# A cross-window attention kernel: steps reordered at both ends, and x's high and low parts made for two tiles at a time

## The chip, the cores and the metric

One core of a Trainium2 chip runs the whole program. The metric is device time in microseconds (us) of one execution; a kernel is judged by the median of its runs.

## The reference, cut to what matters

`x` is 2 x 1024 x 256, `cond` 2 x 256, everything float32; 16 heads of 64.

```
q = x @ WQ + bq ; k = x @ WK + bk                    # per token, 1024 wide
ak = cond @ WK + bk ; av = cond @ WV + bv            # one more key and value per batch row
keys of token l   = [ak, k(l-1), k(l), k(l+1)]       # zeros beyond either end
values of token l = [av, k(l-1), k(l), k(l+1)]
alpha = softmax(q . keys / 8) over the four, per head
out = x + (sum alpha * values) @ WO + bo
```

## The kernel before

The 2048 tokens are 16 tiles of 128. Tile t lives in step t: TensorE makes its keys and queries, VectorE multiplies each query with three shifted keys and reduces (the scores), softmax runs between VectorE and ScalarE, then the three keys are weighted by alpha and added, the sum is transposed on TensorE ("turn"), split into a high and a low part and multiplied with WO ("project"). Every float32 matmul is three matmuls in float32r: high by high, low by high, high by low (`three`, L666 to L669). A high part is a copy on ScalarE, the low part a subtraction on VectorE or GpSimd.

The order on each engine is the order of the code; engines meet in semaphores only. What the prediction touches:

- TensorE starts with `CLEARS` filler matmuls on zeros (L830, L831), then `key_first` (L671), `key_second`, the queries of tile 0, the matrix `A` for the condition's scores (`make_a`), and a loop over steps i (L843). Step i asks for the last third of query i, turns tile i-2, projects, makes the next queries and key i+3. In step 2 it also makes the matrix `m` (`make_m`, L777), which carries the condition's values and the biases through WO. A query's three column ranges are written here q(t,0), q(t,1), q(t,2); they go into banks 0, 1, 2, each of which ScalarE first fills with the bias (`seed_q`, L345).
- ScalarE copies keys out of their two banks (`keep_key`, L335, (j,0) and (j,1)), seeds query banks and the output bank (`seed_out`, L374, which puts x there), weighs the last 14 of the 48 head blocks of a tile (`weigh`, L353: groups of 4, 4 and 6), makes high parts (`high`, L402; `high_x` for a group of four tiles of x, L329), transposed alphas (`keep_alpha`), the stack of alphas for the turn (`high_stack`), the exponential, and the copy of a finished tile to `y` (L493). In step 2 it copies `m` out of its bank (L503 to L507).
- VectorE does the products with the keys (L546), the reduction (L589), the small softmax steps to alpha (L617), and low parts (`low`, L548; `low_x` for a group of x, L569). For the last tile it weighs 32 head blocks itself (L650) and adds the three parts (L654, L657), since no later step covers GpSimd.
- GpSimd weighs the first 34 blocks of tiles 0 to 14 (L306) and adds (L310, L319).
- SyncE's queue carries loads, the shifted copies of the keys and the output. ScalarE's queue issues three small loads at the start.

x comes transposed in groups of four tiles, two groups deep. Group 0 is split for a fast start, group 1 is split while step 0 runs, groups 2 and 3 are split at the end of steps 4 and 8.

The output bank is one for all tiles but the last, which takes the bank of q(·,0) (`out_bank`, L163), so the seed of tile 14 waits until tile 13 has been copied to `y` (L382).

## Time and profile before

| what | value |
|---|---|
| runs | 196.2, 196.48, 355.71 us; median 196.48 |
| profiled execution | 197.57 us, its span 195.4 us |
| mean granted clock of TensorE | 0.982 |
| TensorE busy | 182.3 us, 93% of the span |
| VectorE | 162.5 us, 83% |
| ScalarE | 140.1 us, 72% |
| GpSimd | 147.6 us, 76% |
| chain that ended last | TensorE 77%, VectorE 13%, ScalarE 5%, issue 2% |

The span is what the profiler sees from the first to the last instruction; the profiled execution's own time is 2.2 us more. The chain follows the work back from the last instruction to what released each step. Idle time of an engine that releases nobody in time costs nothing, so the shares are read with each engine's waits beside them. A granted clock of 1 is the upper level of TensorE's clock (2.4 GHz), 0.5 the lower (1.2 GHz).

### The profile page before, as it was taken

The numbers are of one execution on the slowest core, as the hardware profiler recorded it, in microseconds if no ns is written. First come the engines' busy times: TensorE is split into PE (matmuls) and PEld (weight loads), VectorE is DVE, ScalarE is ACT, GpSimd is POOL, SyncE is SP. The second block draws the span as 40 slices with busy tenths as digits, with TensorE's granted clock in tenths as the row PEclk, the third lists the DMA queues.
The fourth block names the chain that finished last, engine by engine and source line by source line (L and its number), as shares of the span: only waits on it lengthen the run. The fifth ranks groups of instructions, "written<-read, shape, count | busy, mean of one in ns | idle before, by whom it ended". The sixth has DMA issues, their size and how long they took to land.

```text
span 195.4 us, 3595 instructions
## 1 busy us (share of the span) xinstructions
PE 182.3 (93%) x1145; PEld 165.5 (85%) x1145; DVE 162.5 (83%) x209; ACT 140.1 (72%) x440; POOL 147.6 (76%) x79
## 2 busy tenths in 40 slices
PE   7999999889999999999999999999999979696694
PEld 5799588778799999999999999999998968585684
DVE  0743988679849699999898999999999899999940
ACT  3764337557797698959696989687878887684950
POOL 2912009799983989999999999998999999998100
PEclk9999999978999999999999999999999999997999
DMA  5998867870648065614771707074708080000001
GB/s 159 422 412 225 263 245 231 307 216 3 180 143 238 5 187 164 198 47 140 207 213 38 215 28 223 24 215 134 220 28 239 2 241 3 27 2 27 30 0 54
DMA packets 11270, 29.09 MB, mean 149 GB/s; under 512 B 2706, under 2 KB 4755, under 8 KB 11124
## 3 DMA queue, kind: packets, MB, share of 16 engines
q1 hardware_dynamic: 10788, 27.81, 46.3%
q10 hardware_dynamic: 464, 1.06, 1.9%
q8 instruction: 9, 0.15, 0.3%
q14 instruction: 9, 0.07, 0.1%
HBM read 9.99 MB, written 2.10 MB: 62 GB/s over the span
## 4 chain that ended last, share of the span: by engine, by line
PE 77%; DVE 13%; ACT 5%; issue 2%; POOL 0%; ACTq 0%; DVEq 0%; POOLq 0%
PE bank L667 20%; PE bank L669 19%; PE bank L668 19%; PE bank L802 6%; DVE bank L589 5%; DVE qk L546 4%; PE bank L831 3%; ACT weighted L367 3%; PE bank L734 3%; DVE at_lo L552 2%; PE bank L758 2%; PE bank L784 2%; PE bank L825 1%; DVE inv L611 1%; ACT bank L351 1%
## 5 line engine op out<-in xcount | busy, mean ns | idle before, releaser
L306 POOL TENSOR_TENSOR weighted<-keys,alpha 128x2176 f32<-128x2176 f32 x15 | 59.5, 3969 | 13.7 <-DVE alpha L617 13.7
L546 DVE TENSOR_TENSOR qk<-bank,keys 128x1152 f32<-128x1152 f32 (+1 forms) x45 | 52.9, 1219 | 7.0 <-PE bank L669 5.8
L367 ACT ACTIVATE weighted<-keys,alpha 128x64 f32<-128x64 f32 x226 | 58.6, 339 | 0.0
L589 DVE TENSOR_REDUCE bank<-qk 128x48 f32<-128x3072 f32 x16 | 53.6, 3352 | 0.1
L667 PE MATMUL bank<-wo_hi,at_hi 128*128 128x256 f32 x128 | 37.9, 296 | 4.7 <-ACT bank L383 4.7
L319 POOL TENSOR_TENSOR weighted<-weighted 128x1024 f32<-128x1024 f32 x15 | 36.0, 2399 | 7.9 <-ACT weighted L367 7.3
L668 PE MATMUL bank<-wo_hi,at_lo 128*128 128x256 f32 x128 | 36.2, 283 | 0.0
L669 PE MATMUL bank<-wo_lo,at_hi 128*128 128x256 f32 x128 | 36.1, 282 | 0.0
L310 POOL TENSOR_TENSOR weighted<-weighted 128x1024 f32<-128x1024 f32 x15 | 36.1, 2404 | 0.0
L667 PE MATMUL bank<-wq_hi,xt_hi 128*128 128x384 f32 (+3 forms) x98 | 33.3, 340 | 1.7 <-ACT bank L351 1.6
L669 PE MATMUL bank<-wq_lo,xt_hi 128*128 128x384 f32 (+3 forms) x98 | 31.8, 325 | 0.0
L668 PE MATMUL bank<-wq_hi,xt_lo 128*128 128x384 f32 (+3 forms) x98 | 31.7, 323 | 0.0
L351 ACT ACTIVATE bank<-bias 128x384 f32<-128x384 f32 (+2 forms) x48 | 21.9, 458 | 13.0 <-DVE alpha L617 9.7
L667 PEld LDWEIGHTS bank<-wo_hi,at_hi 128*128 128x128 f32 x128 | 24.4, 191 | 5.9 <-issue 5.4
L667 PE MATMUL bank<-wk_hi,xt_hi 128*128 128x512 f32 x60 | 24.9, 415 | 0.0
L668 PEld LDWEIGHTS bank<-wo_hi,at_lo 128*128 128x128 f32 x128 | 24.5, 192 | 0.4
L669 PEld LDWEIGHTS bank<-wo_lo,at_hi 128*128 128x128 f32 x128 | 24.5, 191 | 0.0
L343 ACT ACTIVATE keys<-bank 128x512 f32<-128x512 f32 x32 | 18.9, 593 | 7.0 <-PE bank L669 7.0
L668 PE MATMUL bank<-wk_hi,xt_lo 128*128 128x512 f32 x60 | 23.8, 396 | 0.0
L669 PE MATMUL bank<-wk_lo,xt_hi 128*128 128x512 f32 x60 | 23.7, 395 | 0.0
L552 DVE TENSOR_TENSOR at_lo<-bank,at_hi 128x512 fp32r<-128x512 f32 x32 | 21.7, 681 | 0.8 <-ACT at_hi L406 0.8
L667 PEld LDWEIGHTS bank<-wq_hi,xt_hi 128*128 128x128 f32 x98 | 18.7, 191 | 3.4 <-ACT bank L351 2.7
(89 smaller groups left out, 280.4 us busy)
## 6 DMA issues: line engine op xcount, KB each, us to landing
keys<-keys SPq DMA_DIRECT2D x30, 448.0 KB, 4.3
x_raw<-in_x SPq DMA_DIRECT2D x4, 512.0 KB, 4.8
out<-y SPq DMA_DIRECT2D x16, 128.0 KB, 2.4
keys<-keys SPq DMA_DIRECT2D x30, 60.0 KB, 4.2
xt_raw<-in_xt SPq DMA_DIRECT2D x3, 512.0 KB, 5.7
keys<-in_wqt SPq DMA_DIRECT2D x1, 1028.0 KB, 9.6
weighted<-in_wk SPq DMA_DIRECT2D x2, 512.0 KB, 5.0
weighted<-in_wq SPq DMA_DIRECT2D x2, 512.0 KB, 6.6
```

Source lines behind the costliest of these rows:

```text
L306: pool.tensor_tensor(now.rearrange("p (h d) -> p h d", d=D), of.rearrange("p (h d) -> p h d", d=D), a, ALU.mult).then_inc(s_wm, 1)
L310: pool.tensor_tensor(weighted[:, t % 2, 0, :], weighted[:, t % 2, 0, :], weighted[:, t % 2, 1, :], ALU.add).then_inc(s_w01, 1)
L319: pool.tensor_tensor(weighted[:, t % 2, 0, :], weighted[:, t % 2, 0, :], weighted[:, t % 2, 2, :], ALU.add).then_inc(s_att, 1)
L343: act.activation(keys[:, j % RING, CENTRE, n * HALF:(n + 1) * HALF], k_ps[n][:, :], ACT.Copy).then_inc(s_ksb, 1)
L351: act.activation(q_ps[n][:, 0:c1 - c0], bias[:, c0:c1], ACT.Copy).then_inc(s_qbias, 1)
L367: ins = act.activation(weighted[:, t % 2, 2, c0:c0 + D], keys[:, t % RING, 2, c0:c0 + D], ACT.Copy, scale=alpha[:, t % 2, S0 + k:S0 + k + 1])
L546: dve.tensor_tensor(qk[:, :, c0:c1], q, keys[:, t % RING, :, c0:c1], ALU.mult).then_inc(s_qk, 1)
L552: dve.tensor_tensor(at_lo[:, t % 2, half, :], at_ps[n][:, :].rearrange("p (k t) -> p k t", t=P), at_hi[:, t % 2, half, :].bitcast(F32), AL ...
L589: dve.tensor_reduce(s[:, 1:, :], qk[:, :, :].rearrange("p s (h d) -> p s h d", d=D), AX_X, ALU.add).then_inc(s_score, 1)
L667: pe.matmul(out_ap, hi, w_hi, start=first, stop=False, skip_group_check=True)
L668: pe.matmul(out_ap, lo, w_hi, start=False, stop=False, skip_group_check=True)
L669: return pe.matmul(out_ap, hi, w_lo, start=False, stop=last, skip_group_check=True)
```

## The change

The computation stays the same. At the start there is one filler matmul less, and the first half of WK is loaded from ScalarE's queue, ahead of its small loads, in place of SyncE's. In step 1 ScalarE weighs tile 0's last ten blocks between the two copies of key 3. In step 2 TensorE makes key 5 behind q(3,1), no longer ahead of it. The high and low parts of groups 2 and 3 of x are made in halves of two tiles, at the end of steps 4, 6, 8 and 10 (`high_piece`, `low_piece`), and a key waits for its half only. At the end tile 14 gets a bank of its own for its output (that of q(·,1)), its seed and tile 15's come in step 15, TensorE projects tile 14 ahead of the last turn, VectorE makes tile 14's low parts between the two halves of its last products, and ScalarE makes tile 14's high parts ahead of the last tile's blocks.

```diff
--- before.py
+++ after.py
@@ -23,7 +23,7 @@
     CENTRE = 1
     RING = 4
     HALF = 512
-    CLEARS = 14
+    CLEARS = 13
     SCALE = float(D) ** -0.5
     SA = B * H
     GROUP = 4
@@ -161,7 +161,7 @@
         a_const = at_ps[1][:, AT + KC * SA:AT + (KC + 1) * SA]
 
         def out_bank(t):
-            return q_ps[0] if t == NT - 1 else out_ps
+            return {NT - 1: q_ps[0], NT - 2: q_ps[1]}.get(t, out_ps)
 
         def scores_of(t):
             base = SCORE + (t // TB) * H
@@ -194,8 +194,7 @@
                 sp.dma_start(x_raw[:, g % 2, :, :], x_groups[:, g * GROUP:(g + 1) * GROUP, :]).then_inc(s_x[g % 2], 16)
 
             sp.dma_start(xt_raw[:, 0, 0, :, :], xt_pieces[:, 0, :, :]).then_inc(s_xt0, 16)
-            for c in range(KC):
-                sp.dma_start(wk_raw[:, c, :], wk[c * P:(c + 1) * P, :]).then_inc(s_wk[c], 16)
+            sp.dma_start(wk_raw[:, 1, :], wk[P:2 * P, :]).then_inc(s_wk[1], 16)
             for c in range(KC):
                 sp.dma_start(wq_raw[:, c, :], wq[c * P:(c + 1) * P, :]).then_inc(s_wq[c], 16)
             sp.dma_start(bias[:, 0:E], row(bq).broadcast_to([P, E])).then_inc(s_bq, 16)
@@ -322,9 +321,18 @@
 
         @block.scalar
         def _(act):
+            act.dma_start(wk_raw[:, 0, :], wk[0:P, :]).then_inc(s_wk[0], 16)
             act.dma_start(col[:, :], cols).then_inc(s_col, 16)
             act.dma_start(nbk_row[:, :], row(bk)).then_inc(s_bkrow, 16)
             act.dma_start(bo_row[BO:BO + 1, :], row(bo)).then_inc(s_bo, 16)
+
+            def high_piece(m):
+
+                g = m // 2
+                act.wait_ge(s_xt[g % 2], 16 * (g // 2 + 1))
+                act.wait_ge(s_q, NQ * (2 * m - 6))
+                act.wait_ge(s_k, 2 * (2 * m - 6))
+                act.activation(xt_hi[:, g % 2, m % 2, :, :], xt_raw[:, g % 2, m % 2, :, :], ACT.Copy).then_inc(s_xthi, 1)
 
             def high_x(g):
                 act.wait_ge(s_xt[g % 2], 16 * (g // 2 + 1))
@@ -376,7 +384,7 @@
                 if t == 0:
                     act.wait_ge(s_msb, 2 * B)
                     act.wait_ge(s_mlo, B)
-                if t == NT - 1:
+                if t >= NT - 2:
                     act.wait_ge(s_qk, NQ * NT)
                 else:
                     after(act, s_y, t)
@@ -464,14 +472,14 @@
                     if i == 1:
                         act.wait_ge(s_abias, 1)
                     seed_q(i, 2)
+                if 0 <= i - 2 < NT - 1:
+                    keep_alpha(i - 2)
                 if i == NT:
                     high_stack(NT - 1)
-                if 0 <= i - 2 < NT - 1:
-                    keep_alpha(i - 2)
                 if i > 2 and i + 2 < NT:
                     keep_key(i + 2, 1)
-                weigh(i - 1, 0, 4)
                 if i < NT:
+                    weigh(i - 1, 0, 4)
                     high_stack(i - 1)
                 if i + 1 < NT:
                     seed_q(i + 1, 0)
@@ -483,20 +491,23 @@
                 if i <= 2:
                     high_wo(i - 1)
                     keep_key(i + 2, 0)
+                    if i == 1:
+                        weigh(0, 4, ACT_HEADS)
                     keep_key(i + 2, 1)
-                weigh(i - 1, 4, 8)
+                if i == NT:
+                    weigh(i - 1, 0, 4)
+                elif i != 1:
+                    weigh(i - 1, 4, 8)
                 if 0 <= i - 3 < NT:
                     t = i - 3
                     act.wait_ge(s_p2, t + 1)
                     if t >= 2:
                         act.wait_ge(s_out[t % 2], 16 * (t // 2))
                     act.activation(y[:, t % 2, :], out_bank(t)[:, 0:C], ACT.Copy).then_inc(s_y, 1)
-                if i == NT:
-                    seed_out(NT - 2)
-                    seed_out(NT - 1)
-                weigh(i - 1, 8, ACT_HEADS)
-                if i % GROUP == 0 and 2 <= i // GROUP + 1 < NG:
-                    high_x(i // GROUP + 1)
+                if i != 1:
+                    weigh(i - 1, 8, ACT_HEADS)
+                if i % 2 == 0 and 4 <= i // 2 + 2 < NT // 2:
+                    high_piece(i // 2 + 2)
                 if i == 2:
                     exponential(2)
                     act.wait_ge(s_m, 1)
@@ -507,6 +518,9 @@
                                            ACT.Copy).then_inc(s_msb, 1)
                 if 0 <= i - 2 < NT - 2:
                     seed_out(i - 2)
+                if i == NT - 1:
+                    seed_out(NT - 2)
+                    seed_out(NT - 1)
                 if i + 1 < NT:
                     seed_q(i + 1, 1)
                 if i < NT and i != 2:
@@ -565,6 +579,14 @@
                 for n, (c0, c1) in enumerate(QCOLS):
                     q = q_ps[n][:, 0:c1 - c0].unsqueeze(1).broadcast_to([P, 2, c1 - c0])
                     dve.tensor_tensor(qk[:, 0::2, c0:c1], q, keys[:, 0, 0::2, c0:c1], ALU.mult).then_inc(s_qk, 1)
+
+            def low_piece(m):
+                g = m // 2
+                dve.wait_ge(s_xthi, m - 1)
+                dve.wait_ge(s_q, NQ * (2 * m - 6))
+                dve.wait_ge(s_k, 2 * (2 * m - 6))
+                dve.tensor_tensor(xt_lo[:, g % 2, m % 2, :, :], xt_raw[:, g % 2, m % 2, :, :],
+                                  xt_hi[:, g % 2, m % 2, :, :].bitcast(F32), ALU.subtract).then_inc(s_xtlo, 1)
 
             def low_x(g):
                 dve.wait_ge(s_xthi, g + 1)
@@ -634,8 +656,8 @@
                             rows, at = slice(half * D, (half + 1) * D), 32 * b + A0 + half + 64 * (n // 2)
                             dve.tensor_tensor(by_v[rows, at:at + (EC - 1) * (VB + 2) + 1:VB + 2],
                                               at_ps[0][rows, b:b + (EC - 1) * B + 1:B], bvk[rows, :], ALU.add).then_inc(s_avd, 1)
-                if i % GROUP == 0 and 2 <= i // GROUP + 1 < NG:
-                    low_x(i // GROUP + 1)
+                if i % 2 == 0 and 4 <= i // 2 + 2 < NT // 2:
+                    low_piece(i // 2 + 2)
 
 
             t = NT - 1
@@ -648,6 +670,9 @@
                            for v, slot in ((weighted, t % 2), (keys, t % RING)))
                 a = alpha[:, t % 2, S0:S0 + 2 * H].rearrange("p (s h) -> p s h", h=H)[:, :, heads]
                 dve.tensor_tensor(now, of, a.unsqueeze(3).broadcast_to([P, 2, H // 2, D]), ALU.mult).then_inc(s_lastw, 1)
+                if n == 0:
+                    low(NT - 2, 0)
+                    low(NT - 2, 1)
             for n in range(2):
                 now = weighted[:, t % 2, :, n * HALF:(n + 1) * HALF]
                 dve.wait_ge(s_lastw, n + 1)
@@ -655,9 +680,6 @@
                 dve.wait_ge(s_last01, n + 1)
                 dve.wait_ge(s_lastatt, (n + 1) * H // 2)
                 dve.tensor_tensor(now[:, 0, :], now[:, 0, :], now[:, 2, :], ALU.add).then_inc(s_lastsum, 1)
-                if n == 0:
-                    low(NT - 2, 0)
-                    low(NT - 2, 1)
             low(NT - 1, 0)
             low(NT - 1, 1)
 
@@ -707,7 +729,7 @@
                 if j == 2:
                     pe.wait_ge(s_xthi, 1)
                     pe.wait_ge(s_xlo1, 1)
-                after(pe, s_xtlo, j // GROUP)
+                after(pe, s_xtlo, j // GROUP if j < 2 * GROUP else j // 2 - 2)
                 hi, lo = part(xt_hi, j), part(xt_lo, j)
                 for n in halves or (0, 1):
                     after(pe, s_ksb, 2 * (j - 1) + n + 1)
@@ -857,7 +879,7 @@
                     project(i - 3, 1)
                 if i + 1 < NT:
                     query(i + 1, 0)
-                if i > 1 and i + 3 < NT:
+                if i > 2 and i + 3 < NT:
                     key(i + 3)
                 if 1 <= i - 2 < NT - 2:
                     project(i - 2, 0)
@@ -865,13 +887,15 @@
                     turn_alpha(i - 1)
                 if i + 1 < NT:
                     query(i + 1, 1)
-
-
+                if i == 2:
+                    key(5)
+
+
+            project(NT - 2, 0)
+            project(NT - 2, 1)
             turn(NT - 1, 0)
             turn_alpha(NT - 1)
-            project(NT - 2, 0)
             turn(NT - 1, 1)
-            project(NT - 2, 1)
             project(NT - 1, 0)
             project(NT - 1, 1)
 
```

What moves, in the engines' own order (an index behind bank is its number: banks 0 to 2 are the query's, 3 and 4 the keys', 5 and 6 the turn's, 7 the output's; `weighted<-keys,alpha` is one head block weighed).

ScalarE, step 1, before: both copies of key 3, then ten blocks of tile 0, then the seed of q(2,1).

```order
L343 ACTIVATE keys<-bank3 128x512 [waits s_k,s_a]
L343 ACTIVATE keys<-bank4 128x512 [waits s_k,s_a]
L367 ACTIVATE weighted<-keys,alpha 128x64 [waits s_alpha]
L367 ACTIVATE weighted<-keys,alpha 128x64 x3
L367 ACTIVATE weighted<-keys,alpha 128x64 [waits s_alpha]
L367 ACTIVATE weighted<-keys,alpha 128x64 x5
L351 ACTIVATE bank1<-bias 128x384 [waits s_qk]
```

ScalarE, step 1, in the change:

```order
L351 ACTIVATE keys<-bank3 128x512 [waits s_k,s_a]
L375 ACTIVATE weighted<-keys,alpha 128x64 [waits s_alpha]
L375 ACTIVATE weighted<-keys,alpha 128x64 x9
L351 ACTIVATE keys<-bank4 128x512 [waits s_k,s_a]
L359 ACTIVATE bank1<-bias 128x384 [waits s_qk]
```

The copy of the second half of key 3 now stands behind the ten blocks, directly ahead of the seed.

TensorE, step 2, before: behind q(3,0) comes key 5, whose end is shown apart, ahead of the transposed stack of alphas and q(3,1).

```order
L667 MATMUL bank0<-wq_hi,xt_hi 128x384
L668 MATMUL bank0<-wq_hi,xt_lo 128x384
L669 MATMUL bank0<-wq_lo,xt_hi 128x384
L667 MATMUL bank3<-wk_hi,xt_hi 128x512 [waits s_ksb,s_xtlo]
L668 MATMUL bank3<-wk_hi,xt_lo 128x512
L669 MATMUL bank3<-wk_lo,xt_hi 128x512
```

```order
L669 MATMUL bank4<-wk_lo,xt_hi 128x512
L808 MATMUL bank6<-ident,stack 96x128 [waits s_lo1,s_stlo]
L667 MATMUL bank1<-wq_hi,xt_hi 128x384 [waits s_qbias]
L668 MATMUL bank1<-wq_hi,xt_lo 128x384
L669 MATMUL bank1<-wq_lo,xt_hi 128x384
L667 MATMUL bank1<-wq_hi,xt_hi 128x384
```

TensorE, step 2, in the change:

```order
L689 MATMUL bank0<-wq_hi,xt_hi 128x384
L690 MATMUL bank0<-wq_hi,xt_lo 128x384
L691 MATMUL bank0<-wq_lo,xt_hi 128x384
L830 MATMUL bank6<-ident,stack 96x128 [waits s_lo1,s_stlo]
L689 MATMUL bank1<-wq_hi,xt_hi 128x384 [waits s_qbias]
L690 MATMUL bank1<-wq_hi,xt_lo 128x384
L691 MATMUL bank1<-wq_lo,xt_hi 128x384
L689 MATMUL bank1<-wq_hi,xt_hi 128x384
L690 MATMUL bank1<-wq_hi,xt_lo 128x384
L691 MATMUL bank1<-wq_lo,xt_hi 128x384
L689 MATMUL bank3<-wk_hi,xt_hi 128x512 [waits s_ksb,s_xtlo]
L690 MATMUL bank3<-wk_hi,xt_lo 128x512
```

The stack and q(3,1), which waits for its seed, now follow q(3,0) directly; key 5 comes behind.

TensorE, the tail, before: the last turn's second half (bank 6) stands between the halves of tile 14's projection (bank 7).

```order
L669 MATMUL bank7<-wo_lo,at_hi 128x256
L802 MATMUL bank6<-ident,weighted 128x128 [waits s_altsb,s_lo1,s_lastsum]
L802 MATMUL bank6<-ident,weighted 128x128 x3
L667 MATMUL bank7<-wo_hi,at_hi 128x256 [waits s_lo1]
L668 MATMUL bank7<-wo_hi,at_lo 128x256
L669 MATMUL bank7<-wo_lo,at_hi 128x256
```

TensorE, the tail, in the change:

```order
L690 MATMUL bank1<-wo_hi,at_lo 128x256
L691 MATMUL bank1<-wo_lo,at_hi 128x256
L847 MATMUL bank1<-m_ext,alpha_t 128x256 [waits s_altsb]
L824 MATMUL bank5<-ident,weighted 128x128 [waits s_lo0,s_lastsum]
L824 MATMUL bank5<-ident,weighted 128x128 x3
L830 MATMUL bank6<-ident,stack 96x128 [waits s_lo1,s_stlo]
L824 MATMUL bank6<-ident,weighted 128x128 [waits s_altsb,s_lo1,s_lastsum]
L824 MATMUL bank6<-ident,weighted 128x128 x3
L689 MATMUL bank0<-wo_hi,at_hi 128x256 [waits s_seed,s_lo0]
```

Tile 14's projection (bank 1) ends with its closing matmul ahead of both halves of the last turn, and tile 15's (bank 0) follows the turn directly.

## Rows read from the trace of the kernel before

**Rows 1.** TensorE's timeline, 38 to 59 us: start, duration (us), engine, line, operation.
```profile
38.11 0.27 PE L808 MATMUL bank<-ident,stack 128*96 128x128 f32 x1
...
39.83 0.44 PE L667 MATMUL bank<-wq_hi,xt_hi 128*128 128x384 f32 x1 [1.45 <-ACT bank L351]
...
41.25 0.40 PE L667 MATMUL bank<-wq_hi,xt_hi 128*128 128x288 f32 x1
...
47.42 3.62 PE L784 MATMUL bank<-wo_raw,x_raw 128*128 128x256 f32 x16
...
52.74 0.40 PE L667 MATMUL bank<-wk_hi,xt_hi 128*128 128x512 f32 x1
...
55.53 0.27 PE L808 MATMUL bank<-ident,stack 128*96 128x128 f32 x1
...
56.69 0.30 PE L667 MATMUL bank<-wq_hi,xt_hi 128*128 128x288 f32 x1
...
57.49 1.03 PE L802 MATMUL bank<-ident,weighted 128*128 128x128 f32 x8
...
58.28 0.37 PE L667 MATMUL bank<-wo_hi,at_hi 128*128 128x256 f32 x1
```

**Rows 2.** TensorE's waits, 38 to 196 us: line, releaser; total us, times, longest.
```profile
PE bank L667 <- ACT bank L383: 4.7, 3, 2.3
```

**Rows 3.** VectorE's timeline, near 154 us.
```profile
154.43 2.22 DVE L546 TENSOR_TENSOR qk<-bank,keys 128x1152 f32<-128x1152 f32 x2 [0.43 <-PE bank L669]
```

**Rows 4.** TensorE's timeline, the start: the filler matmuls.
```profile
1.31 6.31 PE L831 MATMUL bank<-at_hi 128*128 128x512 f32 x14 [1.31 <-POOL at_hi L265]
```

**Rows 5.** ScalarE's timeline, the start: first high half of Wk.
```profile
5.79 1.06 ACT L415 ACTIVATE wk_hi<-weighted 128x1024 fp32r<-128x1024 f32 x1 [0.64 <-DMA weighted<-in_wk]
```

**Rows 6.** ScalarE's timeline, step 1.
```profile
36.42 0.60 ACT L343 ACTIVATE keys<-bank 128x512 f32<-128x512 f32 x1 [2.58 <-PE bank L669]
...
36.91 2.48 ACT L367 ACTIVATE weighted<-keys,alpha 128x64 f32<-128x64 f32 x10
```

**Rows 7.** GpSimd's timeline, tile 0's last sum.
```profile
39.54 2.37 POOL L319 TENSOR_TENSOR weighted<-weighted 128x1024 f32<-128x1024 f32 x1 [1.54 <-ACT weighted L367]
```

**Rows 8.** ScalarE's timeline, step 2: first copy of m, seed of q(3,1).
```profile
51.70 0.38 ACT L503 ACTIVATE m_ext<-bank 64x256 fp32r<-64x256 f32 x1 [0.91 <-PE bank L787]
...
54.08 0.48 ACT L351 ACTIVATE bank<-bias 128x384 f32<-128x384 f32 x1
```

**Rows 9.** Busy time by stretch: us, engines' busy us, TensorE's granted clock (PEclk), DMA.
```profile
42.00:44.50 2.50, 2.50 (x13) 2.48 (x12) 2.47 (x3) 1.39 (x5) 2.50 (x1) 0.50 0.53 141
...
178.50:181.00 2.50, 2.50 (x13) 2.27 (x12) 2.33 (x8) 0.62 (x4) 1.88 (x2) 0.50 0.00 0
```

**Rows 10.** TensorE's timeline, the tail.
```profile
180.33 1.66 PE L802 MATMUL bank<-ident,weighted 128*128 128x128 f32 x8
...
185.00 0.63 PE L802 MATMUL bank<-ident,weighted 128*128 128x128 f32 x4 [1.48 <-DVE at_lo L552]
...
187.70 0.66 PE L802 MATMUL bank<-ident,weighted 128*128 128x128 f32 x4 [0.34 <-DVE weighted L657]
...
188.11 0.37 PE L667 MATMUL bank<-wo_hi,at_hi 128*128 128x256 f32 x1
...
189.72 0.28 PE L667 MATMUL bank<-wo_hi,at_hi 128*128 128x256 f32 x1
```

**Rows 11.** VectorE's timeline, step 8: low part of a group of x.
```profile
114.15 1.22 DVE L573 TENSOR_TENSOR xt_lo<-xt_raw,xt_hi 128x1024 fp32r<-128x1024 f32 x1
```

**Rows 12.** GpSimd's product, all 15: min/median/max ns, first and last start.
```profile
L306 POOL TENSOR_TENSOR weighted<-keys,alpha x15: 3844/3847/4759, 29.3 to 171.5; 128x2176 f32<-128x2176 f32 x15
```

**Rows 13.** ScalarE's timeline, the tail: high copies, second products.
```profile
182.79 1.06 ACT L406 ACTIVATE at_hi<-bank 128x512 fp32r<-128x512 f32 x2
...
184.84 2.01 ACT L367 ACTIVATE weighted<-keys,alpha 128x64 f32<-128x64 f32 x8
```

**Rows 14.** VectorE's timeline, the tail: last low part.
```profile
189.03 0.69 DVE L552 TENSOR_TENSOR at_lo<-bank,at_hi 128x512 fp32r<-128x512 f32 x1 [0.78 <-ACT at_hi L406]
```

## Prediction

> **What bounds the kernel now.** I read the views in this order: the page's engine shares and chain, TensorE's waits, the timelines of both ends engine by engine, and the granted clock of the stretches behind the gaps. TensorE is busy 93% of the span, so the question is where it is not. From 38 us on, its waits come to five groups. One is the gap of 1.45 us at 39.83 [rows 1]; all others lie after 158 us, the largest being three gaps of 4.7 us in total for the seed of the output bank, the longest 2.3 us [rows 2]. In between, some 118 us, TensorE never waits: what is saved on VectorE, ScalarE or GpSimd there is worth nothing. The middle begins wherever the first 57 us let it. At 154.43 VectorE waits for TensorE a last time [rows 3] and then runs without a gap up to the last tile's alpha: three steps set by VectorE, and behind them a tail in which TensorE again has the last word. So the change is worth what it takes out of TensorE's time before the middle, plus what it takes out of the tail.
>
> **The start.** One of 14 filler matmuls goes; they take 6.31 us, 0.45 each [rows 4], at the lower of the two clock levels. The real matmuls follow the fillers at once, while the first high half of Wk was ready at 5.79 + 1.06 = 6.85 us [rows 5], 0.6 us earlier, and its load now starts earlier too. So the first real matmul comes 0.45 us sooner. If the fast clock arrives when it did before, the first 0.45 us of real work run at half rate and give back half, 0.22. I take 0.3, between 0.23 and 0.45. The outer bounds are 0 (the two loads share the way and come no earlier) and 0.64 (the clock rises early, the load decides, and all of ScalarE's idle time before that high half goes). On ScalarE's queue the bias, condition and column loads go behind the new load. Their readers are far off.
>
> **Steps 1 and 2.** Before, the ten products of tile 0 (2.48 us) stood behind the copy of key half (3,1), for which ScalarE sat idle 2.58 us, and the seed of q(2,1) stood behind the ten [rows 6]. Now the ten fill that idle time, and seed and exponential come 2.4 us earlier; alpha 1 and the seed of q(2,2) follow by as much and are in time. TensorE's new times, from its rows [rows 1], all at the fast clock:
> - at 38.11 turn_alpha and q(2,1) take 56.69 - 55.53 = 1.16, to 39.27; q(2,2) takes 57.49 - 56.69 = 0.80, to 40.07.
> - The turn of tile 0 waits for GpSimd's last sum. It stood idle 1.54 us for ScalarE's products and now starts at 38.00, ends at 40.37 [rows 7]. Turn at 40.4, taking 58.28 - 57.49 = 0.79, to 41.2. A new wait of 0.33.
> - key(4) takes 55.53 - 52.74 = 2.79, to 43.99. Then the matrix m and q(3,0) take 52.74 - 47.42 = 5.32, to 49.31.
> - Now the moved step. Before, key(5) stood here, and covered ScalarE while it copied m out and seeded. With key(5) moved behind q(3,1), TensorE asks at 49.34 for the seed of q(3,1). That seed ends 54.08 + 0.48 - 51.70 = 2.86 us after the first copy of m [rows 8], and that copy starts 51.70 - 47.42 = 4.28 after key(4), at 48.27. So the seed ends at 51.13, and TensorE stands idle for about **1.84 us**, where it had no gap at all.
> - q(3,1) (some 1.1) and key(5) (2.79) end at 55.1, where q(3,2) begins. Before: 56.69. Gain: **1.6 us**.
>
> In that 1.6 hides the clock. Behind the old gap the granted clock fell to 0.50 [rows 9], the lower level. The stretch from 41.25 to 47.42 (q(2,2), turn, key(4)) took 6.17 us where the same work at the fast clock takes 0.80 + 0.79 + 2.79 = 4.38 [rows 1]: a fall costs **1.79 us**. The idle time itself has grown: 1.45 and some 0.3 before, 0.33 and 1.84 now. If the clock falls behind the new gap too, the 1.6 becomes -0.2. What gaps do to the clock is seen in three: it fell after 1.45 and after 2.3 [rows 1, 2, 9], it held after the 1.48 at 185.00 (the next four transposes take 188.11 - 187.70 = 0.41, the fast rate) [rows 10]. A gap of 1.84 lies between the two that were followed by a fall, so a fall is likelier than not. The Trainium skill ("TensorE: Matmul & The Clock Gate", HAM oscillation) says that only pauses longer than any of these cost the fast clock. The fall after 1.45 us [rows 1, 9] speaks against it. By it the clock would hold, which is the second case below.
>
> **The pieces of x.** Two passes on VectorE of 1.22 us [rows 11], in steps 4 and 8, become four of about 0.6 in steps 4, 6, 8 and 10; ScalarE's high parts likewise. GpSimd's product ran 4.76 instead of 3.85 us beside such a pass [rows 12]; that now happens four times by some half. TensorE had no wait there even with the whole pass, so half of one costs **nothing**, and saves nothing. Without that cover each piece would cost its 0.6, at most 2.4 in all. The loads of x on SyncE's queue keep their places.
>
> **The tail.** Tile 14 gets a bank of its own. Before, the second half of its projection (189.72 - 188.11 = 1.61 us with its closing matmul) stood between the last turn, at 187.70, and the last tile's own projection, while TensorE had idled 1.48 us before 185.00 [rows 10]. Now both halves go ahead. The high copies of tile 14 can start when the first four transposes are through, 0.83 after 180.33, and end near 182.6; then come eight products of 2.01, a short copy to y, and eight more of 2.01, ending near 187.0 against 184.84 + 2.01 = 186.85 [rows 10, 13]. ScalarE gains nothing. The last turn stays where it was or slips by 0.2. TensorE, free at 185.00 - 1.48 = 183.52, needs about 1.5 + 1.61 for tile 14, and is done by 186.7. Gone: 1.61. Given back: 0.2 of slip, and 0.15 in which the second half of the last projection waits for its low part (before, that part was done at 189.03 + 0.69, just as the projection began [rows 10, 14]). I take **1.25**; bounds 0.4 (the last sum, now behind two low parts on VectorE, slips by 0.8) and 1.6.
>
> **Sum.** The profiled execution took 197.57 us, 1.09 above the median of 196.48. On it: -0.3 (start) - 1.6 + 1.79 (steps 1 and 2 with a fall) - 1.25 (tail) = -1.36, so 196.2; at the median **195.1**.
>
> **The rivals.**
> - *The clock behaves as before* (forecast, 0.5): a fall in both, or in neither, which gives the same, since without it steps 1 and 2 lose 1.79 - 1.6 = 0.19 either way. 195.1.
> - *The fast clock holds behind the new gap, after falling behind the old one* (0.27): 196.48 - 0.3 - 1.6 - 1.25 = 193.3. For it: the 1.48 us gap that had no fall. Against: the 1.45 us gap that had one.
> - *The gap moves and brings a fall that the timed runs did not have* (0.15, the slower side): the profiled run is 1.09 longer than the median, which is the order of one fall, so the timed runs may have kept the fast clock. Then 196.48 - 0.3 + 0.19 + 1.79 - 1.25 = 196.9. It decides by whether the 1.84 us at 49.3 to 51.1 are followed by a granted clock of 0.50.
> - *The tail does not do what its order says* (0.08): the last sum slips by as much as the projection gains. 195.1 + 1.25 = 196.3.
>
> The range is 193.0 to 197.0: the second case with the rest of the start's upper bound at its low end, the slower side at its high end. About 2% is what a measurement of this kernel can tell from no change. That is 3.93 us, so faster means below 192.55. Even the second case with the upper bounds of start and tail gives 193.3 - 0.34 - 0.35 = 192.6, so 0.06 is left for what lies outside the bounds. Slower means above 200.4, which needs a further fall and a lost tail: 0.04. Within: 0.90.
>
> **What would show it.** Start: first real matmul near 7.0 instead of 7.45. Steps 1 and 2: no gap near 39, one of about 0.3 before the first turn, one of about 1.8 with ScalarE's seed as releaser before q(3,1). Clock: a stretch of 0.50 behind it, or none. Middle: no wait of TensorE to about 158, as before. Tail: tile 14's projection without a gap behind tile 13's, the last turn near the products' end, 1.2 us less from there to the end. I am wrong if TensorE's gap in step 2 is much shorter than 1.8 us, if the pieces give it a wait in the middle, or if VectorE's changed order makes the last sum the end's limit.

## The result, and the profile after

The changed kernel took **196.81 us** at the median of 20 runs (194.6 to 211.14), the kernel before 196.94 in the same job. The forecast was 195.1, range 193.0 to 197.0. The profiled execution took 197.29 us, its span is 195.4 us as before. A run's time goes with its mean granted clock (before: 195.86 to 196.71 us at 1.00, around 198 at 0.982, around 201 at 0.974), so a ratio here counts only the runs within 1.5% of their kernel's fastest, and "at full clock" means the runs with a mean of 0.998 or more. The ratio (changed over before, 95% interval in brackets) is 0.9946 [0.9919, 0.9972], some 1.1 us less, well within the 2% that counts as the same. At full clock: **before 196.22** (mean of nine, from the jobs below), **changed 194.97** (mean of six), 1.25 less. The medians differ by 0.13 only; 14 of the changed kernel's 20 runs have a lower clock than that.

The start in the changed kernel's timeline (start, duration in us, engine, line, operation, idle time before it and its releaser), engine by engine; [rows 4, 5] are their answers of before:

```profile
1.31 5.21 PE L853 MATMUL bank<-at_hi 128*128 128x512 f32 x13 [1.31 <-POOL at_hi L264]
7.08 0.73 PE L699 MATMUL bank<-wk_hi,xt_hi 128*128 128x512 f32 x2 [0.56 <-ACT wk_hi L423]
10.31 0.73 PE L708 MATMUL bank<-wk_lo,xt_hi 128*128 128x512 f32 x2 [0.31 <-DVE wk_lo L539]
...
5.44 0.63 ACT L420 ACTIVATE xt_hi<-xt_raw 128x512 fp32r<-128x512 f32 x1 [1.45 <-DMA xt_raw<-in_xt]
5.98 2.10 ACT L423 ACTIVATE wk_hi<-weighted 128x1024 fp32r<-128x1024 f32 x2
...
7.06 3.20 DVE L539 TENSOR_TENSOR wk_lo<-weighted,wk_hi 128x1024 fp32r<-128x1024 f32 x2 [0.18 <-ACT wk_hi L423]
...
7.40 3.51 POOL L267 TENSOR_SCALAR nbk_row<-nbk_row 1x1024 f32<-1x1024 f32 x1 [5.90 <-DMA nbk_row<-in_bk]
```

The fillers end earlier, and TensorE waits: 0.56 us for the high half of Wk, 0.31 us for a low part. The moved load brought nothing forward. The first piece of x is at 5.44, ScalarE stood idle 1.45 us for it, and so the high half of Wk starts at 5.98, not before 5.79 [rows 5]. GpSimd's product of the bias row now lies beside VectorE's low parts of Wk.

Steps 1 and 2 on TensorE, against [rows 1], and the granted clock of stretches (length, TensorE's busy time and instructions, PEclk, DMA), against [rows 9]:

```profile
38.57 0.27 PE L830 MATMUL bank<-ident,stack 128*96 128x128 f32 x1
...
40.87 1.09 PE L824 MATMUL bank<-ident,weighted 128*128 128x128 f32 x8
...
51.93 0.44 PE L689 MATMUL bank<-wq_hi,xt_hi 128*128 128x384 f32 x1 [1.75 <-ACT bank L359]
...
53.09 0.42 PE L689 MATMUL bank<-wk_hi,xt_hi 128*128 128x512 f32 x1
...
57.43 0.29 PE L689 MATMUL bank<-wq_hi,xt_hi 128*128 128x288 f32 x1
...
58.22 1.04 PE L824 MATMUL bank<-ident,weighted 128*128 128x128 f32 x8
```
```profile
53.40:56.70 3.30, 3.30 (x9) 0.50 0.12 45
...
179.70:183.00 3.30, 2.95 (x14) 0.50 0.03 5
```

The gap of 1.45 us is gone; one of 1.75 stands before q(3,1), with ScalarE's seed as releaser. Behind it the clock fell to its lower level (0.50, 1.2 GHz): key(5) took 57.43 - 53.09 = 4.34 instead of 2.79, so this fall costs 1.55 us.

The tail: the last alpha (VectorE), the two halves of the last turn, the last copy to y (ScalarE), against [rows 10, 13]:

```profile
181.01 0.22 DVE L639 TENSOR_TENSOR alpha<-bank,inv 128x64 f32<-128x64 f32 x1
...
187.37 0.60 PE L824 MATMUL bank<-ident,weighted 128*128 128x128 f32 x4
...
188.91 0.63 PE L824 MATMUL bank<-ident,weighted 128*128 128x128 f32 x4 [0.83 <-ACT alpha_t L403]
...
192.78 0.38 ACT L506 ACTIVATE y<-bank 128x256 f32<-128x256 f32 x1 [2.33 <-PE bank L847]
```

TensorE has no wait left before the first half, but 0.83 us before the second, for ScalarE's copy of the last alpha. From the start of alpha to the start of the copy to y this took 192.78 - 181.01 = 11.77 us, with a stretch of 0.50 in it.

### The profile page after: what moved, and what is told of

It is laid out like the page before. It is cut to its first block, busy times and chain, and to the rows that moved or that the text cites. A ratio compares the mean times of both kernels' runs of the same rounds, so it can differ in the third digit from the quotient of the medians.

```text
span 195.4 us, 3601 instructions
## 1 busy us (share of the span) xinstructions
PE 181.7 (93%) x1144; PEld 163.8 (84%) x1144; DVE 163.3 (84%) x211; ACT 140.6 (72%) x442; POOL 146.4 (75%) x79
## 4 chain that ended last, share of the span: by engine, by line
PE 73%; DVE 18%; ACT 3%; DMA 2%; issue 2%; DVEq 0%; ACTq 0%
PE bank L689 21%; PE bank L691 20%; PE bank L690 19%; DVE bank L611 7%; PE bank L824 6%; DVE qk L560 5%; PE bank L756 3%; DMA xt_raw<-in_xt 2%; DVE at_lo L566 2%; PE bank L780 2%; DVE wk_lo L539 2%; PE bank L830 1%; PE bank L847 1%; ACT m_ext L517 1%; DVE top L622 1%
## 5 line engine op out<-in xcount | busy, mean ns | idle before, releaser
L689 PE MATMUL bank<-wo_hi,at_hi 128*128 128x256 f32 x128 | 37.7, 295 | 4.7 <-ACT bank L391 4.7
L691 PE MATMUL bank<-wk_lo,xt_hi 128*128 128x512 f32 x60 | 24.4, 406 | 0.0
L690 PE MATMUL bank<-wk_hi,xt_lo 128*128 128x512 f32 x60 | 24.3, 405 | 0.0
```

Source lines behind the costliest of these rows:

```text
L689: pe.matmul(out_ap, hi, w_hi, start=first, stop=False, skip_group_check=True)
L690: pe.matmul(out_ap, lo, w_hi, start=False, stop=False, skip_group_check=True)
L691: return pe.matmul(out_ap, hi, w_lo, start=False, stop=last, skip_group_check=True)
```

## The experiments

All but the last were timed in five rounds against the kernel before. A quoted edit is against the changed kernel unless it says otherwise.

**Wk back on SyncE's queue.**
```diff
-            act.dma_start(wk_raw[:, 0, :], wk[0:P, :]).then_inc(s_wk[0], 16)
-            sp.dma_start(wk_raw[:, 1, :], wk[P:2 * P, :]).then_inc(s_wk[1], 16)
+            for c in range(KC):
+                sp.dma_start(wk_raw[:, c, :], wk[c * P:(c + 1) * P, :]).then_inc(s_wk[c], 16)
```


> The changed kernel with both halves of Wk loaded on SyncE's queue again, behind the first piece of x; the 13 fillers stay. Theory (two loads at once share the way, so the first piece of x lands late, and the bias row behind the load puts GpSimd's product beside VectorE's low parts of Wk): the first high part of x starts near 4.5 us instead of 5.44, the low parts of Wk take 2.5 us instead of 3.20, turn_alpha of tile 0 comes at 37.7 to 38.1 instead of 38.57, and the time is 0.5 to 0.8 us below the changed kernel at the same granted clock. Rival (the loads are not it, the start's 0.46 us is the clock's): first real matmul and turn_alpha where the changed kernel has them, time within 0.2 us of it.

Ratio 0.9942 [0.9892, 0.9993]; 194.65 and 195.5 us at full clock, no gain that shows. Timeline, ScalarE, VectorE and GpSimd, then TensorE's make_a and VectorE's first use of the shifted keys:

```profile
4.09 0.63 ACT L420 ACTIVATE xt_hi<-xt_raw 128x512 fp32r<-128x512 f32 x1 [0.57 <-DMA xt_raw<-in_xt]
5.39 1.06 ACT L423 ACTIVATE wk_hi<-weighted 128x1024 fp32r<-128x1024 f32 x1 [0.66 <-DMA weighted<-in_wk]
...
6.48 1.23 DVE L539 TENSOR_TENSOR wk_lo<-weighted,wk_hi 128x1024 fp32r<-128x1024 f32 x1 [0.95 <-ACT wk_hi L423]
...
3.70 2.76 POOL L268 TENSOR_SCALAR nbk_row<-nbk_row 1x1024 f32<-1x1024 f32 x1 [2.19 <-DMA nbk_row<-in_bk]
...
19.56 3.66 PE L780 MATMUL bank<-keys,by_a 128*32 128x257 f32 x16
...
20.57 2.42 DVE L581 TENSOR_TENSOR qk<-bank,keys 128x768 f32<-128x768 f32 x3 [0.48 <-DMA keys<-keys]
```

The loads work as the theory says: x at 4.09 instead of 5.44, both low parts 1.23 instead of one of them 2.06, make_a 0.58 us earlier (20.14 in the changed kernel). But the gain is not all kept: VectorE waits 0.48 us for the shifted copies of the keys, and turn_alpha comes at 38.40, only 0.17 earlier, later than the theory's 37.7 to 38.1; q(3,1) starts 0.34 earlier (51.59 for 51.93). The 0.5 to 0.8 us that the theory expected of the whole time do not show in two runs.

**The bias row ahead of Wk.** ScalarE's queue issues the load of nbk_row first, then Wk's half.

> The changed kernel with the bias row's load ahead of the half of Wk on ScalarE's queue. Theory (GpSimd's product of that row, moved beside VectorE's low parts of Wk, makes them 3.20 instead of 2.5 us and lays a wait of 0.3 us open): the product runs from about 4.5 to 7.3 again, the low parts take 2.5 us, make_a starts near 19.8 instead of 20.14. Rival (the late part is the loads themselves, and this one comes another 0.5 us later): first real matmul near 7.5, make_a at 20.1 to 20.6. At full clock between 194.5 and 195.5 us.

Ratio 0.9985 [0.9931, 1.0039], no run at full clock. Both theories are half right:

```profile
4.28 0.63 ACT L420 ACTIVATE xt_hi<-xt_raw 128x512 fp32r<-128x512 f32 x1 [0.27 <-DMA xt_raw<-in_xt]
7.38 2.01 ACT L423 ACTIVATE wk_hi<-weighted 128x1024 fp32r<-128x1024 f32 x2 [2.47 <-DMA weighted<-in_wk]
...
8.47 2.37 DVE L539 TENSOR_TENSOR wk_lo<-weighted,wk_hi 128x1024 fp32r<-128x1024 f32 x2 [2.75 <-ACT wk_hi L423]
...
2.32 2.76 POOL L267 TENSOR_SCALAR nbk_row<-nbk_row 1x1024 f32<-1x1024 f32 x1 [0.82 <-DMA nbk_row<-in_bk]
```

With GpSimd's product out of the way the two low parts take 2.37 us instead of 3.20. But the high half of Wk starts 1.4 us later (7.38 for 5.98), after 2.47 us of waiting for its load, and x comes 1.16 earlier, so in these rows x and Wk take way from each other: the first real matmul is at 8.49, make_a at 20.98, outside both expectations.

**One filler less, alone.** The kernel before with `CLEARS = 13`.

> The kernel before with 13 instead of 14 fillers and nothing else; both halves of Wk stay on SyncE's queue. Theory (the prediction's filler term by itself: the high half of Wk is ready before the fillers end, so 0.45 us of TensorE's time goes, half of it given back at the slower clock): first real matmul near 7.0, turn_alpha of tile 0 at 37.7 to 37.9 instead of 38.11, 0.2 to 0.45 us below the runs of the kernel before at full clock (195.9 to 196.5). Rival (the end of the start is set by the shifted copies of the keys and the condition's matrix, not by the first matmul): turn_alpha between 38.0 and 38.4, time within 0.15 us of the kernel before.

Ratio 1.0017 [0.9962, 1.0071]; 196.38 us in the one run at full clock, against 196.22. No gain shows, but before's own runs spread from 195.86 to 196.71, so one run can't rule out 0.3 either. Its profile has a fall of the granted clock to 0.50 in the start, as that of the next one has, so the two can be set side by side, though each has its own fall: make_a 24.29 here and 24.83 there, turn_alpha 42.71 and 43.27. In this pair the 0.5 us of the loads is kept.

**The pieces of x undone**, whole groups in steps 4 and 8.

> The changed kernel with x's high and low parts of the third and fourth group in whole passes again, in steps 4 and 8. Theory (TensorE never waits in the middle, so the pieces are worth nothing): the runs at full clock at 194.6 to 195.3 us as those of the changed kernel, no wait of TensorE between 60 and 155 us. Rival (the whole pass of 1.22 us, beside which GpSimd's product takes 4.76 us, delays a step's alpha): a wait of TensorE in step 4 or 8 and 0.3 to 1.2 us more.

Ratio 0.9932 [0.9887, 0.9976], 194.86 us in the one run at full clock: the same as far as one run tells. TensorE has no wait between 62 and 158 us in either, and in the changed kernel GpSimd's longest product is 4.23 us where it was 4.76 [rows 12].

This profile shows a fall that no pause right ahead of it explains. TensorE was busy throughout the 3 us before, with the column matmuls of the condition between the keys':

```profile
10.50:13.50 3.00, 3.00 (x22) 0.96 1.01 422
14.00:23.00 9.00, 9.00 (x32) 0.50 0.51 138
```

It moves make_a from 20.14 to 24.83, 4.7 us. The changed kernel's profile has the same stretches at 1.00.

**key(5) ahead of q(3,1) again.**
```diff
-                if i > 2 and i + 3 < NT:
+                if i > 1 and i + 3 < NT:
                     key(i + 3)
...
-                if i == 2:
-                    key(5)
```


> The changed kernel with key(5) ahead of q(3,1) in step 2 again, as before the change; nothing else. Theory (key(5) covered ScalarE's copies of m and the seed; moved, it laid the 1.75 us gap open, and the fall of the clock came behind that gap): no gap near 52, no stretch of 0.50 there, q(3,2) near 54.1 instead of 57.43, and 1.75 us less than those runs of the changed kernel whose clock did not fall (193.0 to 193.4), 3.3 less than those where it did. Rival (what steps 1 and 2 save is given back, since VectorE or ScalarE then sets the pace): a wait of TensorE that the changed kernel does not have, in steps 3 to 6, and a time within 0.3 us of it.

**193.03, 193.03 and 193.05 us at full clock**, 193.26 at the median; ratio 0.9814 [0.9751, 0.9876], better than both kernels, and no later version is clearly better. The page's line of the granted clock (40 slices of the span) in the changed kernel, then turn_alpha of tile 0, the turn of tile 1 and the clock's line here:

```profile
PEclk9999999999969999999999999999999999998799
```
```profile
38.56 0.27 PE L830 MATMUL bank<-ident,stack 128*96 128x128 f32 x1
...
54.80 1.03 PE L824 MATMUL bank<-ident,weighted 128*128 128x128 f32 x8
```
```profile
PEclk9999999999999999999999999999999999999999
```

The gap is gone, and with it the fall; no wait takes its place (0.3 us before q(2,2) is the largest in the stretch). At full clock key(5)'s move costs 194.97 - 193.04 = 1.93 us: the 1.75 of the gap and 0.2 besides.

**The gap filled.** After turn_alpha of tile 1, eight matmuls into the banks of the keys:
```diff
+                if i == 2:
+                    pe.wait_ge(s_ksb, 10)
+                    for n in range(FILL):
+                        pe.matmul(k_ps[n % 2][:, :], part(xt_hi, 4)(0), wk_hi[:, 0, 0:HALF], start=True, stop=True)
                 if i + 1 < NT:
                     query(i + 1, 1)
```


> The changed kernel with eight matmuls of 512 columns in the 1.75 us gap before q(3,1), into the banks of the keys, read by nobody. Theory (the clock falls because TensorE stands idle there): no stretch of 0.50 behind it in any profile, key(5) takes 2.79 us, and the runs at 196.6 to 197.3 us disappear, so the median falls to 194.7 to 195.5. Rival (the fall is not the gap's; the chip takes the clock back at such a place anyway): runs at a mean clock of 0.982 and 196.6 to 197.3 us are as frequent as with the gap.

194.93 and 194.94 us at full clock, as with the gap: so the idle time is replaced, not saved. The profile has no fall behind q(3,1). But its clock fell in the start, two other runs are at 0.973 and 0.982, and so the median (196.88; ratio 0.9893 [0.9819, 0.9967]) did not come down to the expected 194.7 to 195.5; that none of six runs lies between 196.6 and 197.3 proves little. Where the clock fell in runs without a profile can't be seen.

**Steps 1 and 2 undone:** key(5) as above, and tile 0's products back behind key half (3,1).

> The changed kernel with steps 1 and 2 as before: tile 0's products behind key half (3,1), key(5) ahead of q(3,1). Start, pieces and tail stay changed. It tells what both moves of steps 1 and 2 do together at full clock, where the changed kernel takes 194.6 to 195.3 us. By the prediction (without a fall the steps lose 0.19 us): 194.4 to 195.1. By the two profiles' times of tile 1's turn, each less its fall (55.70 and 56.67, of which 0.46 is the start's): the changed steps cost 0.51, so this takes 194.1 to 194.8. A gap of about 1.45 us near 40 should be back and none near 52.

Ratio 0.9877 [0.9826, 0.9929]; 194.77 and 194.91 us at full clock, 0.13 under the changed kernel and inside its spread (194.60 to 195.33): both moves together cost about nothing, nearer the prediction's 0.19 than the 0.51. The gap of 1.45 was back, and the clock held behind it.

**The tail undone:** one bank for tile 14, the old order in the last steps of ScalarE, VectorE and TensorE.

> The changed kernel with the tail as before: one bank for tile 14, its projection around the last turn, the old order of seeds, products and low parts. By the prediction's sum the time rises by 1.25 us, by the two profiles' stretches from the last alpha to the last y (11.77 against 12.57) by 0.80. Rival (the last sum slips by as much as the projection gained): within 0.3 us of the changed kernel. The gap of about 1.5 us before the last tile's first turn should be back.

Ratio 0.9995 [0.9955, 1.0035]; 196.53 to 196.79 at full clock, mean of seven 196.63. **The tail is worth 1.66 us**, more than either number expected. In its profile the wait before the last tile's first turn is back, at 1.13 us. The tail's moves were undone together, so no run tells them apart.

**The last alpha's turn first**, with key(5) ahead: TensorE's turn_alpha of tile 15 ahead of its turn, ScalarE's copy of it ahead of the high part.

> The changed kernel with key(5) ahead of q(3,1) again, and in the tail the turn of the last tile's alpha ahead of the last tile's turn, its copy ahead of the high part (in the changed kernel TensorE waits 0.83 us for that copy). Theory: the wait of 0.83 goes, the second half of the last turn starts when VectorE's last sum is through, 0.35 us earlier, so 192.7 us at full clock against 193.03 with key(5) alone. Rival (VectorE's last sum, not the copy, sets that turn): 193.0.

192.78 and 193.13 us at full clock, ratio 0.9793 [0.9740, 0.9847]: no different from key(5) alone. The copy's wait is gone and VectorE's last sum stands in its place:

```profile
184.47 0.66 PE L824 MATMUL bank<-ident,weighted 128*128 128x128 f32 x4 [0.61 <-DVE weighted L682]
```

**key(5) ahead and Wk on SyncE's queue.**

> The changed kernel with key(5) ahead of q(3,1) and both halves of Wk on SyncE's queue: the change without the two parts that the runs so far showed to cost time. At full clock key(5) alone gave 193.03 us against some 194.97; the loads put make_a 0.58 us earlier, of which 0.17 was left at turn_alpha of tile 0. Theory (the parts add up): 192.5 to 192.9 us at full clock, make_a near 19.56, q(3,1) without a wait over 0.4 us, and an interval against the kernel before that lies below 1. Rival (the start ends with the shifted copies of the keys, whatever the loads do): 193.0 to 193.2.

193.05 at full clock, ratio 0.9812 [0.9756, 0.9868]. The parts do not add up. In the profile (a run at 0.991) TensorE reached turn_alpha at 38.10, 0.46 earlier than with key(5) alone, and then waited 0.58 us before q(3,1): ScalarE's seed came at 52.54 instead of 51.39, as VectorE ahead of it had waited for the shifted copies of the keys:

```profile
42.01 3.49 DVE L560 TENSOR_TENSOR qk<-bank,keys 128x1152 f32<-128x1152 f32 x3 [2.14 <-DMA keys<-keys]
```

So here the rival holds: what the loads give at the start is lost again to those copies.

**key(5) halved around q(3,1)**, with Wk on SyncE's queue.

> As the version with key(5) ahead and Wk on SyncE's queue, but key(5) halved: its first half ahead of q(3,1), its second behind. Theory (what counts is that TensorE has 1.75 us of work there; the half is 1.4 us): a wait of 0.3 to 0.4 us before q(3,1) instead of 1.75, and the time of the whole key ahead plus 0.0 to 0.4 us at full clock, 192.5 to 193.3. Rival (any wait there takes the clock as the long one did): a stretch of 0.50 behind it in the profile and 194.5 or more.

193.23 at full clock, ratio 0.9819 [0.9756, 0.9882]; a wait of 0.2 us before q(3,1), no fall in the profile. Half a key covers what has to be covered.

**The kernel before, a second profile.**

> The kernel before once more, for a second profile. Theory (the start's 0.46 us is the change's): turn_alpha of tile 0 at 38.0 to 38.2 as in the first. Rival (the start differs by some tenths between executions, as the shifted copies of the keys land): 38.3 to 38.6, with VectorE waiting for those copies. If the clock does not fall behind the 1.45 us gap, tile 1's turn comes near 55.7.

196.71 us with the clock at 1.00 throughout. The fillers, the first real matmul and VectorE's wait for the shifted keys; turn_alpha, the gap, q(2,2), make_m and tile 1's turn; then the last alpha, two seeds, second products, last sum, second half of the last turn and last copy to y:

```profile
1.31 5.38 PE L831 MATMUL bank<-at_hi 128*128 128x512 f32 x14 [1.31 <-POOL at_hi L265]
7.03 0.73 PE L677 MATMUL bank<-wk_hi,xt_hi 128*128 128x512 f32 x2 [0.34 <-ACT wk_hi L415]
...
20.86 2.42 DVE L567 TENSOR_TENSOR qk<-bank,keys 128x768 f32<-128x768 f32 x3 [0.45 <-DMA keys<-keys]
...
38.69 0.27 PE L808 MATMUL bank<-ident,stack 128*96 128x128 f32 x1
...
40.41 0.45 PE L667 MATMUL bank<-wq_hi,xt_hi 128*128 128x384 f32 x1 [1.45 <-ACT bank L351]
...
41.83 0.40 PE L667 MATMUL bank<-wq_hi,xt_hi 128*128 128x288 f32 x1
...
46.60 3.62 PE L784 MATMUL bank<-wo_raw,x_raw 128*128 128x256 f32 x16
...
56.66 1.03 PE L802 MATMUL bank<-ident,weighted 128*128 128x128 f32 x8
...
179.46 0.22 DVE L617 TENSOR_TENSOR alpha<-bank,inv 128x64 f32<-128x64 f32 x1
...
183.38 0.69 ACT L383 ACTIVATE bank<-x_raw 128x256 f32<-128x256 f32 x2
184.01 2.01 ACT L367 ACTIVATE weighted<-keys,alpha 128x64 f32<-128x64 f32 x8
...
186.12 0.69 DVE L657 TENSOR_TENSOR weighted<-weighted 128x512 f32<-128x512 f32 x1 [0.90 <-ACT weighted L367]
...
186.87 0.66 PE L802 MATMUL bank<-ident,weighted 128*128 128x128 f32 x4 [0.33 <-DVE weighted L657]
...
192.02 0.38 ACT L493 ACTIVATE y<-bank 128x256 f32<-128x256 f32 x1 [2.54 <-PE bank L825]
```

Three things follow. The rival on the start holds: turn_alpha is at 38.69, later than its 38.3 to 38.6 and than in the changed kernel (38.57), VectorE having waited 0.45 us for the shifted keys. All 14 fillers took 5.38 us here, not 6.31 [rows 4], and TensorE waited 0.34 us behind them for the high half of Wk, so one filler less would have gained nothing. And the same gap of 1.45 us [rows 1] has no fall behind it here. Without one, turn_alpha to tile 1's turn takes 56.66 - 38.69 = 17.97 us, with one 57.49 - 38.11 = 19.38 [rows 1]: the fall in the first profile cost 1.41, not 1.79: q(2,2) to make_m takes 46.60 - 41.83 = 4.77 without a fall, not the 4.38 that the prediction added up.

## Why the prediction was right or wrong

The change came out close: -1.36 forecast, -1.25 measured at full clock. The 195.1 itself did not: it stood on a median of three runs, 196.48, and 20 runs of the changed kernel have their median at 196.81, 0.2 inside the range. And the closeness is luck, since two terms were wrong and cancel. At full clock the ledger by kernels is: tail -1.66, steps 1 and 2 +0.13, pieces 0, which leaves +0.28 for the start. That rest is a difference, not a measurement: it takes the parts to add up, which they did not with key(5) and the loads both moved back, and rests in part on one or two runs.

- **The start: no gain where 0.3 was forecast, rather a loss.** The step that failed is "its load now starts earlier too". It starts earlier, and the first piece of x pays: 5.44 for 4.09 to 4.52 in the six profiles with the old loads. The bound named for this, 0, was no bound, since "their readers are far off" failed too: the bias row behind the new load came late, and GpSimd's product of it slowed VectorE's low parts from 2.51 us (both, before) to 3.20, one of them from 1.23 to 2.06. The Trainium skill ("DMA: Bandwidth & Descriptors", Issuing engines are not separate DMA queues) says that transfers started by several engines run on the same DMA engines and interleave; the rows of x agree. The Trainium skill also says ("SBUF — State Buffer", Who interferes with whom) that a VectorE instruction with two inputs in SBUF, the memory on the chip in which these tiles lie, contends with a GpSimd instruction that reads SBUF; 3.20 against 2.37 agrees.
- **How much of that is left at 38 us** is less sure. Over the profiles without a fall in the start, turn_alpha came at 38.11 and 38.69 before, at 38.10 to 38.40 with 13 fillers and the old loads (three), at 38.51 to 38.76 with the change's loads (five): means of 38.40, 38.29, 38.60. So the loads took about 0.3, and the 0.1 between the first two is less than two profiles of one kernel differ by. At the end of the kernel the loads' cost does not show: with key(5) ahead, 193.05 at full clock with the old loads (one run) and 193.04 with the new. The filler's own step failed too: that the real matmuls follow the fillers at once held in before's first profile and not in its second. In the twelve profiles with 13 fillers these took 4.57 to 5.90 us in all. The granted clock reads 1.00 over them, so no row shows the lower level at which the prediction puts them.
- **Steps 1 and 2: the mechanism held.** The gap was 1.75 for 1.84; what they lose without a fall 0.13 for 0.19, by the runs at full clock and by the profiles, where turn_alpha to tile 1's turn takes 58.22 - 38.57 - 1.55 = 18.10 us in the changed kernel and 17.97 before. The price of a fall was too high: 1.79 forecast, 1.41 and 1.55 measured. That the moved key(5) was the cover of ScalarE's seed, and that its place alone decides, is shown: 1.93 us.
- **The clock: the forecast case as far as can be seen.** The profiles before and after each have a fall behind a gap, as forecast. But a gap does not decide it. Of nine profiles of kernels with a gap of 1.45 to 2.16 us in steps 1 and 2, four fell there (1.45, 1.59, 1.75 and 2.16) and five held (three of 1.45, two of 1.59); of five without one (0 to 0.6 us), none fell, which with five may be chance. The rule of the Trainium skill that was weighed ("TensorE: Matmul & The Clock Gate", HAM oscillation), that only longer pauses cost the fast clock, is contradicted by four of the nine. So both rivals on the clock happen, in different runs of one kernel: six of the 20 were at full clock. Why one execution falls and the next does not stays open.
- **The pieces: right**, nothing, by the one run at full clock and by TensorE's missing waits.
- **The tail: right in kind, too small.** "ScalarE gains nothing" is the step that failed. The two seeds (0.69 us together) that stood ahead of its second products moved into step 15, and these end 181.48 + 2.02 - 177.59 = 5.91 us after the last alpha where they ended 184.01 + 2.01 - 179.46 = 6.56. The prediction's list has no seeds there either, but lets the high copies end near 182.6, 2.3 us after that profile's alpha (180.28); they end 178.33 + 1.08 - 177.59 = 1.82 after it. At full clock the last sum starts 186.12 - 179.46 = 6.66 us after the last alpha before, and 183.60 - 177.59 = 6.01 with the new tail (the version with key(5) ahead, whose clock held):

```profile
174.49 0.98 ACT L391 ACTIVATE bank<-x_raw 128x256 f32<-128x256 f32 x3
...
177.59 0.22 DVE L639 TENSOR_TENSOR alpha<-bank,inv 128x64 f32<-128x64 f32 x1
178.33 1.08 ACT L414 ACTIVATE at_hi<-bank 128x512 fp32r<-128x512 f32 x2 [0.21 <-PE bank L824]
...
181.48 2.02 ACT L375 ACTIVATE weighted<-keys,alpha 128x64 f32<-128x64 f32 x8
...
183.60 0.69 DVE L682 TENSOR_TENSOR weighted<-weighted 128x512 f32<-128x512 f32 x1 [0.27 <-ACT weighted L375]
184.57 0.63 PE L824 MATMUL bank<-ident,weighted 128*128 128x128 f32 x4 [0.83 <-ACT alpha_t L403]
...
188.44 0.38 ACT L506 ACTIVATE y<-bank 128x256 f32<-128x256 f32 x1 [2.33 <-PE bank L847]
```

  So the second half of the last turn does not slip by 0.2; it comes 0.43 earlier (186.87 - 179.46 = 7.41 us after alpha, 184.57 - 177.59 = 6.98 here). Behind it 1.28 are saved, where 1.61 - 0.15 was expected. From alpha to y: 12.56 before, 10.85 here, 1.71 less. In the changed kernel's own profile 0.92 of it went to the stretch of 0.50 that lay in its tail (11.77).

## What to carry to other kernels

Before moving work off a place, ask what it covers there: key(5) looked like work that could go anywhere, and was the only thing between ScalarE's seed and a stall, worth more than all that the change gained. The load moved to a second queue was paid for here by the first queue's first load and by the small one queued behind it, so follow those to their readers. Where a sum has several small terms, time each by undoing it alone: an end that fits can hide two misses.

## What was not expected of the hardware

The clock fell without a pause right ahead of it: in three profiles, in the start, in the one shown with TensorE busy for 3.00 of 3.00 us before, at a price of 4.7 us, larger than anything the change moved. What sets this off stays open. And the start varies by itself: two profiles of the same kernel reached turn_alpha at 38.11 and 38.69, for the most part by whether the shifted copies of the keys had landed (make_a was only 0.18 apart).
